# Row counts of the tiles of a two-layer graph kernel: 112, 110 and 98 against 128, 48 and 128

## Chip, cores and metric

One Trainium2 chip (trn2), all 8 cores, the same program on each with its own slice of the data. Cores 0 to 3 are one die, 4 to 7 the other. The metric is the device time of the slowest core, in microseconds (us), lower is better.

## What is computed

Two graph layers over 10,000 nodes with 128 features, all in float32. The large operand is the dense 10,000 x 10,000 matrix `adj`, 400 MB; both layers use it, the second through a nonlinear function of each element.

```python
h = item_feat @ W_item.T + b_item
b = x @ W_user.T + b_user
x = layernorm(x + relu(adj @ h + b))
msg = x @ W + B
weights = where(adj < 1.0, exp(-(1/adj - 1)**2 / 0.5), 0)
x = layernorm(x + weights @ msg)
```

## The kernel before

**Who does what.** Each core owns 1,250 output nodes (`OWN`); the other 8,750 are its `OTHERS`. Layer 1 is computed for all nodes on every core, in 9 blocks of output columns: blocks 0 to 7 are 1,024 columns wide (`WIDE`), block 8 has the 558 that are left of the 8,750. The owned 1,250 columns are accumulated beside them. So every core reads the whole of `adj`, transposed and laid out per core on the host, once.

**Tiles.** The 10,000 source nodes (the contraction) are cut into 79 tiles (`TILE`). Of `OTHERS`: 64 tiles of 128 rows, then, for the rest of 558, four of 112 and one of 110 (tiles 64 to 68). Of `OWN`: nine of 128 and a last of 98 (tiles 69 to 78). A tile's rows are the partitions of its buffer.

**Units.** `place_units` cuts the stream into 436 units. A unit of block b is two neighbouring tiles of equal row count (three in block 8) by the block's width; a unit with b None is one tile by the 1,250 owned columns, put after a given position of a block ("own unit"). Each block of 1,024 columns holds 41 stream units: 32 of 128x2048, two of 112x2048, one of 110x1024, four of 128x2048, then 128x1024 and 98x1024. Blocks 1 to 7 have 8 to 10 own units each (block 1 has 8, blocks 2 and 4 have 10, the others 9).

**What one unit passes through.** SyncE (SP) issues its load into one of 7 buffers `raw` (`RAW`), in order, as soon as TensorE has finished the unit 7 back (L474 to L477). ScalarE (ACT) waits for the load and rounds it to `high` (L620; 3 buffers, `HALVES`); VectorE (DVE) writes `low = raw - high` (L783). TensorE (PE) multiplies three times, `feat_high` by `high` (L835), `feat_low` by `high` (L839), `feat_high` by `low` (L844), each in columns of at most 512 into `stream0` and `stream1`, or `first_own` and `both_own` for an own unit. Each engine goes through the units in the same fixed order (`for x in range(pl.LAST_X)`); there is no scheduler.

**Own units carry the second layer too.** Their 1,250 columns go through a chain of mask (DVE, L778), log, inverse, square and exponential (ACT, L597 to L613, DVE, L767) into one of three `weights` buffers, and are then multiplied with the messages (`apply`, L879, into `second_own` and `both_own`). Fourteen of them are needed before their messages exist: POOL stores those weights to DRAM (`early_weights`, L533) and SP reads them back at the end (L487). Three tiles are read again from `adj` (L537).

**The turn of a block.** After the last unit of a block ACT moves the sums out (L568), and adds, transposes, statistics and messages of its nodes follow over the next 20 units.

## Time and profile before

| | us |
|---|---|
| runs shown: lowest, median, highest of 3 | 1427.08, 1433.61, 1435.09 |
| the profiled execution, its time | 1420.57 |
| its span on the slowest core (core 5) | 1418.6 |
| its span on the fastest core (core 6) | 1391.9 |
| busy on core 5: PE, DVE, ACT | 1340.9, 1141.6, 1076.6 |
| share of the DMA engines on core 5: loads issued by SP | 88.1% |
| moved on core 5 | 428.60 MB |

The profile is of one execution, that of 1420.57 us. Two microseconds of it lie outside the span of core 5; it is 13.0 us below the median of the runs shown. A busy PE is one that has a matmul recorded in flight; since ends of matmuls are modelled, a short stall between two of them can be hidden in it.

### The profile page before, as it was taken

The numbers are of one execution on the slowest core, as the hardware profiler recorded it, in microseconds if no ns is written. First come the engines' busy times: TensorE is split into PE (matmuls) and PEld (weight loads), VectorE is DVE, ScalarE is ACT, GpSimd is POOL, SyncE is SP. The second block draws the span as 40 slices with busy tenths as digits, with TensorE's granted clock in tenths as the row PEclk, the third lists the DMA queues.
The fourth block names the chain that finished last, engine by engine and source line by source line (L and its number), as shares of the span: only waits on it lengthen the run. The fifth ranks groups of instructions, "written<-read, shape, count | busy, mean of one in ns | idle before, by whom it ended". The sixth has DMA issues, their size and how long they took to land.

```text
span 1418.6 us, 14945 instructions; the slowest of 8 cores (1391.9 to 1418.6 us)
## 1 busy us (share of the span) xinstructions
PE 1340.9 (95%) x5920; PEld 1040.5 (73%) x5920; DVE 1141.6 (80%) x998; ACT 1076.6 (76%) x796; POOL 23.6 (2%) x49
## 2 busy tenths in 40 slices
PE   6889798999999999989998999999999999999986
PEld 5667567777777687767876787778776777688863
DVE  4778579878987899778976898789987998798862
ACT  4566558878887888878977888788877898798841
POOL 1000000000000000000000000000000000000000
PEclk9999999999999999999999999999999999999999
DMA  8999999998999999999999899999999999997771
GB/s 268 325 295 315 265 302 332 323 296 300 344 327 305 315 330 331 331 280 321 349 303 297 295 343 331 286 329 351 330 317 287 340 334 345 276 315 241 249 228 35
DMA packets 70969, 428.60 MB, mean 302 GB/s; under 512 B 8113, under 2 KB 10003, under 8 KB 32243
## 3 DMA queue, kind: packets, MB, share of 16 engines
q1 hardware_dynamic: 65571, 408.95, 88.1%
q0 software_dynamic: 4752, 18.50, 4.4%
q8 instruction: 47, 0.77, 0.2%
q10 hardware_dynamic: 576, 0.20, 0.1%
q14 instruction: 23, 0.19, 0.0%
HBM read 419.61 MB, written 8.00 MB: 301 GB/s over the span
## 4 chain that ended last, share of the span: by engine, by line
PE 66%; DMA 22%; DVE 6%; ACT 4%; issue 3%; SPq 0%; DVEq 0%; ACTq 0%
DMA raw<-adj 22%; PE stream L844 15%; PE stream L835 15%; PE stream L839 15%; PE second_own L879 8%; DVE low L783 3%; ACT high L620 3%; PE first_own L844 2%; PE both_own L879 2%; PE first_own L839 2%; PE first_own L835 2%; DVE weights L778 1%; PE spare L902 1%; PE stream L858 1%; PE both_own L844 0%
## 5 line engine op out<-in xcount | busy, mean ns | idle before, releaser
L783 DVE TENSOR_TENSOR low<-raw,high 128x2048 fp32r<-128x2048 f32 (+5 forms) x436 | 884.4, 2044 | 228.0 <-ACT high L620 227.2
L620 ACT ACTIVATE high<-raw 128x2048 fp32r<-128x2048 f32 (+5 forms) x436 | 745.4, 1716 | 275.1 <-DMA raw<-adj 228.8
L835 PE MATMUL stream<-high,feat_high 128*128 128x512 f32 (+5 forms) x1422 | 392.7, 398 | 37.3 <-ACT high L620 35.3
L844 PE MATMUL stream<-low,feat_high 128*128 128x512 f32 (+5 forms) x1422 | 375.6, 386 | 14.4 <-DVE low L783 14.0
L839 PE MATMUL stream<-high,feat_low 128*128 128x512 f32 (+5 forms) x1422 | 371.7, 383 | 0.0
L835 PEld LDWEIGHTS stream<-high,feat_high 128*128 128x128 f32 (+3 forms) x1422 | 255.3, 190 | 100.7 <-ACT high L620 53.5
L844 PEld LDWEIGHTS stream<-low,feat_high 128*128 128x128 f32 (+3 forms) x1422 | 258.0, 190 | 84.1 <-DVE low L783 36.1
L839 PEld LDWEIGHTS stream<-high,feat_low 128*128 128x128 f32 (+3 forms) x1422 | 262.8, 190 | 52.9
L879 PE MATMUL second_own<-weights,msg 128*128 128x512 f32 (+1 forms) x268 | 126.3, 593 | 0.0
L778 DVE SCALAR_TENSOR_TENSOR weights<-raw 128x1250 f32<-128x1250 f32 (+2 forms) x76 | 110.6, 1455 | 0.7 <-PE both_own L879 0.7
L613 ACT ACTIVATE weights<-weights 128x1250 f32<-128x1250 f32 (+2 forms) x79 | 97.6, 1235 | 1.2 <-DVE weights L778 0.9
L609 ACT ACTIVATE weights<-weights 128x1250 f32<-128x1250 f32 (+2 forms) x79 | 97.6, 1235 | 0.0
L879 PEld LDWEIGHTS second_own<-weights,msg 128*128 128x128 f32 (+1 forms) x268 | 47.0, 190 | 35.1 <-issue 32.0
L844 PE MATMUL first_own<-low,feat_high 128*128 128x512 f32 (+3 forms) x158 | 51.5, 407 | 9.1 <-DVE low L783 9.1
L767 DVE SCALAR_TENSOR_TENSOR weights<-weights 128x1250 f32<-128x1250 f32 (+2 forms) x40 | 58.2, 1455 | 0.0
L600 ACT ACTIVATE weights<-weights 128x1250 f32<-128x1250 f32 (+2 forms) x40 | 49.4, 1235 | 8.1 <-DVE weights L767 8.1
L835 PE MATMUL first_own<-high,feat_high 128*128 128x512 f32 (+3 forms) x158 | 52.4, 413 | 0.3 <-ACT high L620 0.3
L839 PE MATMUL first_own<-high,feat_low 128*128 128x512 f32 (+3 forms) x158 | 50.1, 398 | 0.0
L879 PEld LDWEIGHTS both_own<-weights,msg 128*128 128x128 f32 (+1 forms) x134 | 25.5, 190 | 32.0 <-issue 32.0
L605 ACT ACTIVATE weights<-weights 128x1250 f32<-128x1250 f32 (+2 forms) x39 | 48.2, 1236 | 0.0
L597 ACT ACTIVATE weights<-weights 128x1250 f32<-128x1250 f32 (+2 forms) x39 | 48.2, 1235 | 0.0
L879 PE MATMUL both_own<-weights,msg 128*128 128x226 f32 (+1 forms) x134 | 36.5, 354 | 0.0
(121 smaller groups left out, 548.2 us busy)
## 6 DMA issues: line engine op xcount, KB each, us to landing
raw<-adj SPq DMA_DIRECT2D x288, 1024.0 KB
raw<-adj SPq DMA_DIRECT2D x73, 625.0 KB
raw<-adj SPq DMA_DIRECT2D x24, 837.0 KB
raw<-adj SPq DMA_DIRECT2D x16, 896.0 KB
early_weights<-weights POOLq DMA_DIRECT2D x9, 625.0 KB, 10.2
raw<-early_weights SPq DMA_DIRECT2D x9, 625.0 KB
x_blk<-x_t POOLq DMA_DIRECT2D x8, 512.0 KB, 11.4
raw<-adj SPq DMA_DIRECT2D x8, 512.0 KB
```

Source lines behind the costliest of these rows:

```text
L597: nc.scalar.activation(w, w, ACT.Exp, scale=-2.0).then_inc(weighted, 1)
L600: nc.scalar.activation(w, w, ACT.Exp, bias=-2.0, scale=-2.0).then_inc(weighted, 1)
L609: nc.scalar.activation(w, w, ACT.Exp, scale=-1.0).then_inc(inverted, 1)
L613: nc.scalar.activation(w, w, ACT.Ln, bias=TINY).then_inc(logged, 1)
L620: nc.scalar.activation(high[x % HALVES][0:rows, 0:cols], raw[x % RAW][0:rows, 0:cols], ACT.Copy).then_inc(high_ready, 1)
L767: nc.vector.scalar_tensor_tensor(w, w, 2.0, w, ALU.subtract, ALU.mult).then_inc(dve_squared, 1)
L778: nc.vector.scalar_tensor_tensor(w, r, 1.0, r, ALU.is_lt, ALU.mult).then_inc(masked, 1)
L783: nc.vector.tensor_tensor(low[x % RAW][0:rows, 0:cols], raw[x % RAW][0:rows, 0:cols], f32(high[x % HALVES][0:rows, 0:cols]), ALU.subtract) ...
L835: nc.tensor.matmul(acc, feat_high[0:rows, t, :], move_high[0:rows, i * wide_all + at:i * wide_all + at + wide], start=starts and i == 0, s ...
L839: nc.tensor.matmul(acc, feat_low[0:rows, t, :], move_high[0:rows, i * wide_all + at:i * wide_all + at + wide], start=False, stop=False, sk ...
L844: last = nc.tensor.matmul(acc, feat_high[0:rows, t, :], move_low[0:rows, i * wide_all + at:i * wide_all + at + wide], start=False, stop=st ...
L879: last = nc.tensor.matmul(sums_own(2, j), message(t), w[0:TILE[t], at:at + wide], start=i == 0 and j < 2, stop=i == TILES - 1, skip_group_ ...
```

## The change

Tile sizes become 128 and a remainder: `OTHERS` is 68 tiles of 128 rows and one of 46, `OWN` nine of 128 and one of 98. The count stays 79. A second list, `PAD`, gives the rows a tile takes in memory: 128, or for a remainder of at most 64 rows the next multiple of 16. The tile of 46 takes 48 rows, that of 98 takes 128. The host fills the added rows of the DRAM layout with zeros. Loads, stores of early weights, the halves (L620, L783) and the chain of weights run over `PAD` rows; matmuls keep contracting over `TILE` rows. Units join neighbours of equal `PAD`, so that tiles 77 and 78 (128 and 98 rows) become one unit. Positions of own units in a block move from 31, 36, 41 to 30, 35, 40, and one of block 0 from 41 to 39. Block 8's two column halves go from 336 and 222 to 384 and 174.

```diff
-        def rest_tiles(rest, count):
-            size = -(-rest // count // 16) * 16
-            return [size] * (count - 1) + [rest - size * (count - 1)]
+        def tiles_of(nodes):
+            return [P] * (nodes // P) + ([nodes % P] if nodes % P else [])
...
-        self.TILE = [P] * full + rest_tiles(rest, self.LAST) + [P] * own_full + rest_tiles(own_rest, own_last)
+        self.TILE = tiles_of(self.OTHERS) + tiles_of(self.OWN)
+        self.PAD = [rows if rows == P else P if rows > P // 2 else -(-rows // 16) * 16 for rows in self.TILE]
...
-        own_unit(0, 41, self.REREAD[1])
+        own_unit(0, 39, self.REREAD[1])
...
-        slots = [(b, pos) for b in range(1, last) for pos in (5, 10, 15, 20, 25, 31, 36, 41)][1:]
+        slots = [(b, pos) for b in range(1, last) for pos in (5, 10, 15, 20, 25, 30, 35, 40)][1:]
...
-                while held < most and t + held < self.TILES and self.TILE[t + held] == self.TILE[t]:
+                while held < most and t + held < self.TILES and self.PAD[t + held] == self.PAD[t]:
...
-            at += sum(self.TILE[t] for t in tiles) * (self.OWN if b is None else self.WIDTH[b])
+            at += sum(self.PAD[t] for t in tiles) * (self.OWN if b is None else self.WIDTH[b])
...
-            return TILE[tiles[0]], len(tiles) * width(x)
+            return pl.PAD[tiles[0]], len(tiles) * width(x)
...
-                            nc.tensor.matmul(acc, feat_high[0:rows, t, :], move_high[0:rows, i * wide_all + at:i * wide_all + at + wide],
+                            nc.tensor.matmul(acc, feat_high[0:TILE[t], t, :], move_high[0:TILE[t], i * wide_all + at:i * wide_all + at + wide],
...
-        units = np.empty(pl.ADJ, adj.dtype)
+        units = np.zeros(pl.ADJ, adj.dtype)
...
+            for i, t in enumerate(tiles):
+                unit[0:pl.TILE[t], i, :] = part[pl.TILE_AT[t]:pl.TILE_AT[t + 1]]
```

All other edits put `pl.PAD[t]` for `TILE[t]` as the row count of a load, a store or an elementwise operation on `raw`, `high`, `low` or `weights`. The layout grows from 400.00 MB to 401.28 MB per core (10,032 rows for 10,000).

**SP, the loads of block 1 from its middle to its end.** Each row is a load into a buffer `raw`, rows (partitions) by columns. Before:

```order
L477 DMA raw<-adj 128x2048
L477 DMA raw<-adj 112x2048 x2
L477 DMA raw<-adj 110x1024
L477 DMA raw<-adj 128x2048
L477 DMA raw<-adj 128x1250
L477 DMA raw<-adj 128x2048 x3
L477 DMA raw<-adj 128x1024
L477 DMA raw<-adj 98x1024
L477 DMA raw<-adj 128x1250
```

And in the changed kernel:

```order
L474 DMA raw<-adj 128x2048 x4
L474 DMA raw<-adj 48x1024
L474 DMA raw<-adj 128x1250
L474 DMA raw<-adj 128x2048 x5
L474 DMA raw<-adj 128x1250
```

Tiles 64 to 67 are now loaded as 128x2048, tile 68 with 48 rows, and the pair 128x1024, 98x1024 is one load.

**ACT, the end of block 1 and its turn.** `high` is the rounding of a unit, `weights` the chain of an own unit, `y` the sums moved out. Before:

```order
L620 ACTIVATE high<-raw 128x2048
L620 ACTIVATE high<-raw 128x1024
L600 ACTIVATE weights<-weights 128x1250
L620 ACTIVATE high<-raw 98x1024
L620 ACTIVATE high<-raw 128x1250
L620 ACTIVATE high<-raw 128x2048
L568 ACTIVATE y<-stream,b_user_col 128x512 x2
```

And in the changed kernel:

```order
L597 ACTIVATE weights<-weights 128x1250
L617 ACTIVATE high<-raw 128x2048
L617 ACTIVATE high<-raw 128x1250
L617 ACTIVATE high<-raw 128x2048
L565 ACTIVATE y<-stream,b_user_col 128x512 x2
```

The last stream unit of the block is one of 2,048 columns instead of two of 1,024; what follows it is the same.

## Rows read from the trace of the kernel before

**Rows 1.** The cores: span in us and mean granted TensorE clock.
```profile
core 5: 1418.6 us, clock 0.988
core 6: 1391.9 us, clock 0.992
```

**Rows 2.** The page, part 2: GB/s moved in each of 40 equal slices.
```profile
GB/s 268 325 295 315 265 302 332 323 296 300 344 327 305 315 330 331 331 280 321 349 303 297 295 343 331 286 329 351 330 317 287 340 334 345 276 315 241 249 228 35
```

**Rows 3.** The page, part 4: the chain that ended last, shares of the span by line.
```profile
DMA raw<-adj 22%; PE stream L844 15%; PE stream L835 15%; PE stream L839 15%; PE second_own L879 8%; DVE low L783 3%; ACT high L620 3%; PE first_own L844 2%; PE both_own L879 2%; PE first_own L839 2%; PE first_own L835 2%; DVE weights L778 1%; PE spare L902 1%; PE stream L858 1%; PE both_own L844 0%
```

**Rows 4.** The page, part 6: the loads of 112x2048, count, KB of one.
```profile
raw<-adj SPq DMA_DIRECT2D x16, 896.0 KB
```

**Rows 5.** Windows of core 5 in block 3: engine busy (x instructions), PEclk, DMA share, GB/s.
```profile
560.00:601.00 41.00, 41.00 (x175) 32.23 (x174) 32.29 (x17) 31.56 (x21) 0.00 (x0) 1.00 0.95 324
601.00:618.00 17.00, 15.30 (x63) 11.05 (x61) 10.87 (x6) 9.28 (x6) 0.00 (x0) 1.00 1.02 228
618.00:630.00 12.00, 10.43 (x42) 7.04 (x40) 8.37 (x6) 10.65 (x8) 0.00 (x0) 1.00 0.96 369
```

**Rows 6.** Windows of core 5 around the lone 112-row load of block 2.
```profile
430.00:436.00 6.00, 6.00 (x29) 4.98 (x28) 5.61 (x4) 4.56 (x4) 0.00 (x0) 1.00 1.02 356
436.00:442.00 6.00, 6.00 (x26) 4.38 (x25) 3.92 (x2) 3.53 (x3) 0.00 (x0) 1.00 1.00 243
442.00:448.00 6.00, 6.00 (x29) 4.97 (x27) 3.74 (x2) 6.00 (x5) 0.00 (x0) 1.00 1.00 398
```

**Rows 7.** Window of core 5, the same tiles in block 5.
```profile
910.00:922.00 12.00, 11.68 (x48) 8.45 (x47) 6.45 (x5) 6.18 (x5) 0.00 (x0) 1.00 0.99 194
```

**Rows 8.** Window of core 6, the same tiles in block 5.
```profile
893.00:905.00 12.00, 12.00 (x52) 9.33 (x51) 10.54 (x7) 9.12 (x7) 0.00 (x0) 1.00 1.00 270
```

**Rows 9.** Timeline of ACT, core 5: start, us, line, tile [idle before <-releaser].
```profile
610.48 1.91 ACT L620 ACTIVATE high<-raw 128x2048 fp32r<-128x2048 f32 x1 [4.36 <-DMA raw<-adj]
...
618.52 1.91 ACT L620 ACTIVATE high<-raw 112x2048 fp32r<-112x2048 f32 x1 [1.27 <-DMA raw<-adj]
```

**Rows 10.** Timeline of ACT, core 5: the block turns after blocks 1 and 7.
```profile
342.28 1.25 ACT L568 ACTIVATE y<-stream,b_user_col 128x512 f32<-128x512 f32 x2
...
1249.06 1.24 ACT L568 ACTIVATE y<-stream,b_user_col 128x512 f32<-128x512 f32 x2
```

**Rows 11.** Timeline of ACT, core 6: the turns after blocks 3, 4 and 5.
```profile
636.53 1.25 ACT L568 ACTIVATE y<-stream,b_user_col 128x512 f32<-128x512 f32 x2
...
784.95 1.25 ACT L568 ACTIVATE y<-stream,b_user_col 128x512 f32<-128x512 f32 x2
...
929.65 1.25 ACT L568 ACTIVATE y<-stream,b_user_col 128x512 f32<-128x512 f32 x2
```

**Rows 12.** Windows of core 5 in block 0: before its last tiles, and over them.
```profile
100.00:142.00 42.00, 39.00 (x180) 30.74 (x179) 34.25 (x26) 29.48 (x22) 3.24 (x6) 0.96 0.98 316
142.00:190.00 48.00, 38.76 (x153) 28.53 (x153) 30.00 (x20) 27.48 (x20) 0.54 (x1) 0.93 0.95 269
```

**Rows 13.** Window of core 5 in block 8, the same tiles.
```profile
1334.00:1346.00 12.00, 12.00 (x77) 10.46 (x76) 9.45 (x7) 11.11 (x13) 1.07 (x2) 1.00 0.75 240
```

**Rows 14.** Window of core 5, a longer stretch.
```profile
250.00:400.00 150.00, 148.24 (x635) 114.59 (x634) 128.64 (x105) 123.64 (x89) 1.60 (x3) 1.00 0.96 317
```

**Rows 15.** Groups of core 5 by form: xcount, busy us, mean ns of one.
```profile
L783 DVE TENSOR_TENSOR low<-raw,high 128x2048 fp32r<-128x2048 f32 x288 | 657.5, 2290 | 189.2 <-ACT high L620 188.8
...
L620 ACT ACTIVATE high<-raw 128x2048 fp32r<-128x2048 f32 x288 | 550.8, 1913 | 207.5 <-DMA raw<-adj 193.2 <-PE stream L844 12.1 <-issue 0.3
...
L839 PE MATMUL stream<-high,feat_low 128*128 128x336 f32 x73 | 21.0, 324 | 0.0
...
L839 PE MATMUL stream<-high,feat_low 128*128 128x222 f32 x73 | 19.4, 267 | 0.0
...
L783 DVE TENSOR_TENSOR low<-raw,high 128x1024 fp32r<-128x1024 f32 x8 | 9.8, 1220 | 0.0
...
L620 ACT ACTIVATE high<-raw 128x1024 fp32r<-128x1024 f32 x8 | 8.4, 1052 | 0.9 <-PE stream L844 0.9
```

More of the change, by code:

```diff
@@ L19, in __init__ @@
         self.WIDE = 2 * BANK
-        def rest_tiles(rest, count):
-            size = -(-rest // count // 16) * 16
-            return [size] * (count - 1) + [rest - size * (count - 1)]
+        def tiles_of(nodes):
+            return [P] * (nodes // P) + ([nodes % P] if nodes % P else [])
         full = self.OTHERS // self.WIDE * (self.WIDE // P)
-        rest = self.OTHERS - full * P
-        self.LAST = -(-rest // P)
-        own_full = self.OWN // self.BANK * (BANK // P)
-        own_rest = self.OWN - own_full * P
-        own_last = -(-own_rest // P)
-        self.TILE = [P] * full + rest_tiles(rest, self.LAST) + [P] * own_full + rest_tiles(own_rest, own_last)
+        self.TILE = tiles_of(self.OTHERS) + tiles_of(self.OWN)
+        self.PAD = [rows if rows == P else P if rows > P // 2 else -(-rows // 16) * 16 for rows in self.TILE]
         self.TILES = len(self.TILE)
+        self.LAST = len(tiles_of(self.OTHERS)) - full
         self.TILE_AT = [sum(self.TILE[:t]) for t in range(self.TILES + 1)]
@@ L536, in _ @@
                     wait_weights_free(pool, u)
-                    pool.dma_start(weights[slot][0:TILE[t], :], adj_of(pl.unit_of_own[t])).then_inc(weights_loaded[slot], 16)
+                    pool.dma_start(weights[slot][0:pl.PAD[t], :], adj_of(pl.unit_of_own[t])).then_inc(weights_loaded[slot], 16)
         @block.scalar
@@ L593, in _ @@
                 for u in pl.stage("w_exp", x):
-                    w = weights[u % WBUFS][0:TILE[pl.uses[u][1]], :]
+                    w = weights[u % WBUFS][0:pl.PAD[pl.uses[u][1]], :]
                     if squared_by_act(u):
@@ L602, in _ @@
                     if squared_by_act(u):
-                        w = weights[u % WBUFS][0:TILE[pl.uses[u][1]], :]
+                        w = weights[u % WBUFS][0:pl.PAD[pl.uses[u][1]], :]
                         act.wait_ge(inverted, u + 1)
@@ L606, in _ @@
                 for u in pl.stage("w_invert", x):
-                    w = weights[u % WBUFS][0:TILE[pl.uses[u][1]], :]
+                    w = weights[u % WBUFS][0:pl.PAD[pl.uses[u][1]], :]
                     act.wait_ge(logged, u + 1)
@@ L610, in _ @@
                 for u in pl.stage("w_log", x):
-                    w = weights[u % WBUFS][0:TILE[pl.uses[u][1]], :]
+                    w = weights[u % WBUFS][0:pl.PAD[pl.uses[u][1]], :]
                     act.wait_ge(masked, u + 1)
@@ L764, in _ @@
                     if not squared_by_act(u):
-                        w = weights[u % WBUFS][0:TILE[pl.uses[u][1]], :]
+                        w = weights[u % WBUFS][0:pl.PAD[pl.uses[u][1]], :]
                         dve.wait_ge(inverted, u + 1)
@@ L769, in _ @@
                     kind, t, _ = pl.uses[u]
-                    w = weights[u % WBUFS][0:TILE[t], :]
+                    w = weights[u % WBUFS][0:pl.PAD[t], :]
                     if kind == "reread":
@@ L776, in _ @@
                         wait_weights_free(dve, u)
-                        r = raw[x % RAW][0:TILE[t], 0:OWN]
+                        r = raw[x % RAW][0:pl.PAD[t], 0:OWN]
                     nc.vector.scalar_tensor_tensor(w, r, 1.0, r, ALU.is_lt, ALU.mult).then_inc(masked, 1)
@@ L823, in _ @@
                     b, tiles = pl.units[x]
-                    rows, wide_all = TILE[tiles[0]], width(x)
+                    wide_all = width(x)
                     starts = x == (pl.first_own_unit if b is None else pl.block_start[b])
@@ L838, in _ @@
                         for acc, at, wide in pieces(x):
-                            nc.tensor.matmul(acc, feat_low[0:rows, t, :], move_high[0:rows, i * wide_all + at:i * wide_all + at + wide],
+                            nc.tensor.matmul(acc, feat_low[0:TILE[t], t, :], move_high[0:TILE[t], i * wide_all + at:i * wide_all + at + wide],
                                              start=False, stop=False, skip_group_check=b is None)
@@ L843, in _ @@
                         for acc, at, wide in pieces(x):
-                            last = nc.tensor.matmul(acc, feat_high[0:rows, t, :], move_low[0:rows, i * wide_all + at:i * wide_all + at + wide],
+                            last = nc.tensor.matmul(acc, feat_high[0:TILE[t], t, :], move_low[0:TILE[t], i * wide_all + at:i * wide_all + at + wide],
                                                     start=False, stop=stops and i == len(tiles) - 1, skip_group_check=b is None)
@@ L955 @@
         parts = [adj[nodes[at:at + wide]][:, nodes].T for at, wide in columns]
-        units = np.empty(pl.ADJ, adj.dtype)
+        units = np.zeros(pl.ADJ, adj.dtype)
         for (b, tiles), at in zip(pl.units, pl.offset):
             part = parts[-1 if b is None else b]
-            rows, count, first = pl.TILE[tiles[0]], len(tiles), pl.TILE_AT[tiles[0]]
-            wide = part.shape[1]
+            rows, count, wide = pl.PAD[tiles[0]], len(tiles), part.shape[1]
             unit = units[at:at + rows * count * wide].reshape(rows, count, wide)
-            unit[:] = part[first:first + rows * count].reshape(count, rows, wide).transpose(1, 0, 2)
+            for i, t in enumerate(tiles):
+                unit[0:pl.TILE[t], i, :] = part[pl.TILE_AT[t]:pl.TILE_AT[t + 1]]
         in_maps.append({"adj": units, "x_t": np.ascontiguousarray(x[nodes].T),
```

4 lines of the change are left out of this document (2 added, 2 removed).

## The prediction

> **What bounds the kernel now.** I read the cores first. All run at one clock, 0.988 and 0.992 of full speed, yet the slowest has a span 26.7 us longer than the fastest, for the same program [rows 1]. So time is lost to something other than work. The GB/s of the 40 slices come next: they should be flat, since every block reads the same bytes, but they dip in the fifth slice, and again about once a block [rows 2]. The chain of waits names the loads of `adj` for 22% of the span and stream matmuls for most of the rest [rows 3]: PE and loads are nearly level, and the chain jumps to the loads where they are late.
>
> The windows show where. In block 3 core 5 moves 324 GB/s for 41 us with PE busy all the time; then 228 GB/s for 17 us, with PE busy 15.30 of 17; then 369 GB/s while PE is still catching up, busy 10.43 of 12 [rows 5]. The slow stretch starts where the loads of tiles 64 to 68 are next in SP's queue, the 112-row and 110-row ones. There are 16 loads of 112x2048, two in each of blocks 0 to 7 [rows 4]. The same tiles dip to 194 GB/s in block 5 [rows 7]. In all of these the DMA share is 0.99 or more: the queues aren't empty, the bytes pass more slowly.
>
> Is it the row count, or the place in the block? One piece of the trace separates them. In the middle of block 2 a single own unit of 112x1250 stands among loads of 128 rows. Around it the core moves 356 and then 398 GB/s, over it 243 [rows 6]. So 112 rows alone are enough, at a place where nothing else is special. I take the row count as the cause.
>
> How it reaches PE: a load is issued only once PE has finished the unit seven back, so the loads are never far ahead, and a slow stretch of 17 us outlasts their lead. ACT waits 4.36 us and 1.27 us for loads in the slow stretch [rows 9], and PE behind it. A core that arrives there with its buffers fuller loses nothing: core 6 moves only 270 GB/s in block 5 and PE is busy 12.00 of 12 [rows 8]. That explains the spread of the spans.
>
> **The change, part by part, on core 5.**
>
> Blocks 2 to 7. The turn of a block marks its end. Core 5 takes 1249.06 - 342.28 = 906.8 us for these six [rows 10]. Core 6, not waiting, takes 144.7 us for block 5, with 9 own units, and 148.4 for block 4, with 10 [rows 11]. Two of the six have 10 own units, four have 9: 2 x 148.4 + 4 x 144.7 = 875.6 us without waits. The difference is 31.1 us, and I take all of it: the change leaves the number of matmuls and their columns alone, so the wait-free time stays.
>
> Block 0. Before its last tiles the core moves 316 GB/s, over them 269 for 48 us, with PE idle for 9.2 us [rows 12]. 48 x 269 / 316 = 40.9, so the loads end 7.1 us earlier. The turn lies in that stretch too, where PE may wait for other things: I take 6, between 3 and 7.
>
> Block 1 has the same tiles, but its waits may come partly from the start of the block. A block's mean loss is 31.1 / 6 = 5.2; I take 3, between 0 and 5.
>
> Block 8 dips as well, to 240 GB/s, but PE is busy 12.00 of 12: nothing [rows 13].
>
> Added bytes: 401.28 for 400.00 MB of `adj`, and 30 rows of 5,000 bytes, out and back, for the one early tile: 1.6 MB, at 317 GB/s [rows 14] 5.0 us of loading. Below it is nothing, above it is 5.0. I take nothing, since after a dip the same core reaches 369 and 398 GB/s [rows 5, 6] where a steady block asks for 317 [rows 14]. If that room were gone, all 5.0 would show.
>
> The 48-row load, 8 times in the stream. Its 197 KB take 0.5 us at 398 GB/s; at worst it holds the queue as long as 128 rows of 1,024 columns at 243 GB/s [rows 6], 524 KB in 2.2 us. I take 0.5, nearest to the loads that also have a row count of 16 times a whole number with nothing slow seen, the 128-row ones; but 112 is such a number too, so this is the least sure term, and 8 x 1.7 = 14 us stays in the range. 
>
> Units: 436 become 427. One ACT step of 2,048 columns takes 1.91 us against twice 1.05, one DVE step 2.29 against twice 1.22 [rows 15]. That frees 0.19 and 0.15 us a block on engines that wait for loads: nothing. What it costs at the turn is a rival below. Positions of own units shift by a unit with the shorter block: nothing, the chain behind each stays the same number of units away.
>
> Block 8's halves: 336 and 222 columns become 384 and 174. Their records are 324 and 267 ns, 0.5 ns a column [rows 15]. What one gains the other loses, unless the short one can't get shorter: then 48 x 0.5 = 24 ns on each of 79 x 3 matmuls, 5.7 us. I take nothing, and keep the 5.7.
>
> **The sum.** 31 + 6 + 3 = 40 us off core 5: span 1418.6 - 40 = 1378.6. The metric is the slowest of eight. Core 6 loses little in blocks 2 to 7, and with 9 off for blocks 0 and 1 would stand at 1391.9 - 9 = 1382.9, an upper value, as some of its other blocks may wait too. So all cores draw together near 1379 to 1383; I take 1382. With the 2 us outside the span the profiled execution would be 1384, against 1420.6. The runs shown have a median 13.0 us above that execution; carried over, **1397**.
>
> **Rivals.**
> 1. *The 48-row loads make a dip of their own.* For it: they are the one new shape, and 112 was a multiple of 16 too. Against it: they hold 0.2 MB of a block's 47. Price 14 us: 1411. A partly kept dip, as PE then waits for something just behind, comes out near it.
> 2. *The waits of the other runs go too.* If the 13 us between the profiled execution and the median are the same stalls, they vanish as well: 1384.
> 3. *The dip belongs to the place, or to the neighbour core's traffic, and not to the rows.* Against it stands the lone load [rows 6]; for it, that a core can dip with no loss [rows 8]. Then only bytes are added: 1434 + 0 to 5, about 1437.
> 4. *The turn becomes the bound, slower.* The last stream unit of each of 8 blocks has 2,048 columns and not 1,024, so from its landing to its last product ACT and DVE take (1.91 - 1.05) + (2.29 - 1.22) = 1.93 us longer [rows 15]. This decides where PE is already waiting for that landing, that is if loads stay late up to the turn, so mostly with rival 3: 1434 + 5 + 8 x 1.93 = 1454.
>
> **How the numbers follow.** A measurement of this kernel can tell about 0.5% from no change, 7 us: 1426 to 1441 is the same. Forecast 0.65; rival 1 0.15, rival 2 0.05, rival 3 0.10, rival 4 0.05. So faster 0.85, same 0.10, slower 0.05. The forecast's own bounds are 1384 and 1397 + 5 + 5.7 = 1408, with 6 more for a smaller gain in blocks 0 and 1: 1414. For the range I go down to 1376, rival 2 with blocks 0 and 1 at their upper gains and luck among the cores, and up to 1424, rival 1 with the unknown costs of bytes and halves on top. That leaves out rivals 3 and 4.
>
> **What would show it.** Right: 12 us windows over tiles 64 to 68 at 300 GB/s or more; 144 to 146 us between turns for blocks with 9 own units, on all cores; spans of the cores within 10 us; PE idle time before L835 for ACT L620 in blocks 2 to 7 nearly gone; block 0 about 6 us shorter; block 8 as long as before. Wrong: windows still near 220 GB/s (rival 3); a short dip just at the 48-row load with waits of a microsecond or two behind it (rival 1); PE waiting at the last stream unit of each block (rival 4); or windows flat and blocks no shorter, which would mean that the waits were never the loads'.

## The result, and the profile after

The changed kernel takes 1409.8 us (median of 4 runs, 1406.63 to 1411.67), the kernel before on the same chip 1433.21 (1427.08 to 1435.09, 4 runs): a ratio of 0.985, with a 95% interval of 0.981 to 0.990. It is faster by some 23 us, 1.5%, where 37 us were forecast. Its profiled execution took 1411.04 us. Of the executions reported below, one of E3 had the cores of one die at a granted clock of 0.87 to 0.89 and took 1494.95 us; it is left out of E3's numbers.

The cores of the changed kernel: span in us and mean granted clock, for [rows 1].

```profile
core 0: 1403.9 us, clock 0.988
core 1: 1408.3 us, clock 0.987
...
core 3: 1386.1 us, clock 0.987
...
core 5: 1405.5 us, clock 0.991
core 6: 1385.6 us, clock 0.987
```

At nearly one clock (0.986 to 0.991 over the eight cores) the spans still differ by 22.7 us. Waits are left, and they differ from core to core.

The page of the changed kernel, which is that of its slowest core, core 1: GB/s in 40 slices, the chain that ended last, and of the costliest groups ACT's rounding (busy, mean ns, idle time ahead of it and what ended it).

```profile
GB/s 269 331 313 310 307 330 335 308 321 331 332 315 329 329 329 311 330 319 333 319 321 302 331 326 314 329 328 326 315 326 328 329 316 334 329 285 224 273 157 19
...
DMA raw<-adj 30%; PE stream L841 13%; PE stream L832 12%; PE stream L836 12%; PE second_own L876 7%; DVE low L780 5%; ACT high L617 3%; PE first_own L841 2%; DVE weights L775 2%; PE both_own L876 2%; PE first_own L832 1%; PE first_own L836 1%; PE stream L855 1%; PE spare L899 1%; DVE weights L764 0%
...
L617 ACT ACTIVATE high<-raw 128x2048 fp32r<-128x2048 f32 (+2 forms) x427 | 742.5, 1746 | 252.5 <-DMA raw<-adj 225.1
```

The slices 2 to 35 read 302 to 335, where [rows 2] went from 265 to 351: the line has become flat, and its peaks went with its dips. The loads' share of the chain went up, from 22% on core 5 [rows 3] to 30% on core 1: with the dips gone, the loads are still what ends the waits.

Windows of core 5 of the changed kernel (engines busy, PEclk, DMA share, GB/s): tiles 64 to 68 in blocks 3, 5 and 6, then the end of block 0, then the long stretch. They answer to [rows 5, 7, 12, 14].

```profile
586.00:598.00 12.00, 12.00 (x52) 9.22 (x52) 8.83 (x6) 8.39 (x6) 0.00 (x0) 1.00 1.00 337
889.00:901.00 12.00, 12.00 (x52) 9.22 (x51) 10.46 (x6) 9.30 (x7) 0.00 (x0) 1.00 0.99 336
1036.00:1048.00 12.00, 11.60 (x50) 8.78 (x49) 9.62 (x6) 9.25 (x7) 0.00 (x0) 1.00 0.98 321
142.00:190.00 48.00, 41.20 (x166) 29.81 (x165) 35.88 (x23) 31.67 (x22) 1.08 (x2) 0.94 0.97 314
250.00:400.00 150.00, 149.86 (x648) 117.31 (x647) 128.77 (x99) 123.79 (x88) 1.06 (x2) 1.00 0.98 327
```

228 and 194 GB/s over those tiles have become 337 and 336, and the end of block 0 went from 269 to 314. Block 6 shows what is left: 321 GB/s at a share of 0.98, nothing slow about the loads, and yet PE is busy 11.60 of 12.

Timeline of ACT, core 5, changed kernel: the turns of blocks 0, 1, 7 and 8, for [rows 10].

```profile
184.90 1.25 ACT L565 ACTIVATE y<-stream,b_user_col 128x512 f32<-128x512 f32 x2
...
329.01 1.27 ACT L565 ACTIVATE y<-stream,b_user_col 128x512 f32<-128x512 f32 x2 [0.81 <-PE stream L841]
...
1226.37 1.27 ACT L565 ACTIVATE y<-stream,b_user_col 128x512 f32<-128x512 f32 x2 [1.12 <-PE stream L841]
...
1350.22 0.88 ACT L565 ACTIVATE x_blk<-stream,b_user_col 128x384 f32<-128x384 f32 x2 [8.27 <-PE stream L841]
```

And those of the kernel before that the prediction did not show, of blocks 0 and 8:

```profile
192.26 1.25 ACT L568 ACTIVATE y<-stream,b_user_col 128x512 f32<-128x512 f32 x2
...
1370.22 0.88 ACT L568 ACTIVATE x_blk<-stream,b_user_col 128x336 f32<-128x336 f32 x2 [8.67 <-PE stream L844]
```

Differences of these starts, and the span's end, give where each microsecond of core 5 went. The last column is the range over all eight cores, the kernel before first:

| us | before | changed | difference | all cores |
|---|---|---|---|---|
| up to the turn of block 0 | 192.3 | 184.9 | -7.4 | 190 to 197; 183 to 187 |
| block 1 | 150.0 | 144.1 | -5.9 | 148 to 153; 142 to 145 |
| blocks 2 to 7 | 906.8 | 897.4 | -9.4 | 880 to 907; 879 to 898 |
| block 8 | 121.2 | 123.9 | +2.7 | 120 to 122; 124 to 125 |
| behind the turn of block 8 | 48.4 | 55.3 | +6.9 | 48 to 48.4; 55 to 56.4 |
| span | 1418.6 | 1405.5 | -13.1 | |

Three things were not forecast so: blocks 2 to 7 gave 9 us and not 31, block 8 takes 3 to 4 us more, and the end behind it 7 to 8 us more, on every core alike.

Two cautions on the 9 us. Core 5 was the slowest core before; over the eight cores the mean of blocks 2 to 7 goes from 894 to 889 us only. And the profiled execution of before was 13 us below its median, that of the changed kernel 1 us above, so this pair shows less than the medians do (9.5 us for 23.4).

PE's idle time for ACT's rounding, core 5, all blocks (us in total, times, longest), before and changed:

```profile
PE stream L835 <- ACT high L620: 35.3, 33, 5.0
...
PE stream L832 <- ACT high L617: 15.2, 14, 4.3
```

It is halved and not gone.

**The end, read closely.** Timeline of PE, core 5, changed kernel, at the last products of block 8:

```profile
1349.73 0.46 PE L841 MATMUL stream<-low,feat_high 98*128 98x384 f32 x2
1354.33 3.75 PE L876 MATMUL second_own<-raw,msg 128*128 128x512 f32 x4 [4.15 <-issue]
```

The window of core 5 there (PEclk is the number ahead of the last two):

```profile
1352.00:1358.00 6.00, 3.67 (x5) 1.63 (x6) 3.60 (x10) 0.23 (x1) 0.00 (x0) 0.50 0.44 141
```

And DVE:

```profile
1350.84 0.81 DVE L693 TENSOR_TENSOR x_blk<-x_blk,feat 128x384 f32<-128x384 f32 x2 [6.44 <-ACT x_blk L565]
1351.56 1.12 DVE L756 SCALAR_TENSOR_TENSOR msg<-spare,n_rstd,b_msg_bc 128x128 f32<-128x128 f32 x4
1352.60 1.63 DVE L756 SCALAR_TENSOR_TENSOR msg<-first_own,n_rstd,b_msg_bc 128x128 f32<-128x128 f32 x6
```

PE stands still for 4.15 us, and its first group of four afterwards takes 3.75 us, at the lower of the two clock levels, where such a group takes 1.88 at the upper one (E4 below). What it waits for is `msg`, the messages of the own nodes: DVE's last of them ends at 1352.60 + 1.63 = 1354.23, and PE starts at 1354.33. DVE was idle for 6.44 us before it wrote them: it waited for block 8's sums, as the block's `add` stands ahead of the messages in its order. That is the planner's doing. Own messages have their place 11 units behind the last own unit (`own_message=11`, L152 before). Before, that was unit 424 + 11 = 435, the last of the stream. Block 8 now has 10 stream units behind the last own unit and not 11, since its tiles 63 to 67, now of equal rows, fill two units and not three; so the place is 416 + 11 = 427, which is the `end_x` where block 8's `sums` and `add` stand first.

**Block 8, read closely.** PE, core 5, with three tiles of one operand per unit: two rows of the changed kernel,

```profile
1334.99 1.03 PE L841 MATMUL stream<-low,feat_high 128*128 128x384 f32 x6
1335.86 1.03 PE L832 MATMUL stream<-high,feat_high 128*128 128x384 f32 x6
```

and two of the kernel before,

```profile
1365.21 0.96 PE L839 MATMUL stream<-high,feat_low 128*128 128x336 f32 x6
1366.02 0.96 PE L844 MATMUL stream<-low,feat_high 128*128 128x336 f32 x6
```

From start to start, three pairs of 384 and 174 columns take 0.87 us, three of 336 and 222 take 0.81: 20 ns more a pair for the same 558 columns, and 79 x 3 x 20 ns = 4.7 us over block 8.

### The profile page after: what moved, and what is told of

It reads as the page before. It is cut to its first block, busy times and chain, and to the rows that moved or that the text cites. A ratio compares the mean times of both kernels' runs of the same rounds, so it can differ in the third digit from the quotient of the medians.

```text
span 1408.3 us, 14909 instructions; the slowest of 8 cores (1385.6 to 1408.3 us)
## 1 busy us (share of the span) xinstructions
PE 1346.0 (96%) x5920; PEld 1042.4 (74%) x5920; DVE 1140.8 (81%) x989; ACT 1074.6 (76%) x787; POOL 23.4 (2%) x49
## 4 chain that ended last, share of the span: by engine, by line
PE 54%; DMA 30%; DVE 9%; ACT 4%; issue 3%; SPq 0%; DVEq 0%; ACTq 0%
DMA raw<-adj 30%; PE stream L841 13%; PE stream L832 12%; PE stream L836 12%; PE second_own L876 7%; DVE low L780 5%; ACT high L617 3%; PE first_own L841 2%; DVE weights L775 2%; PE both_own L876 2%; PE first_own L832 1%; PE first_own L836 1%; PE stream L855 1%; PE spare L899 1%; DVE weights L764 0%
## 5 line engine op out<-in xcount | busy, mean ns | idle before, releaser
L780 DVE TENSOR_TENSOR low<-raw,high 128x2048 fp32r<-128x2048 f32 (+2 forms) x427 | 884.0, 2083 | 207.9 <-ACT high L617 207.0
L617 ACT ACTIVATE high<-raw 128x2048 fp32r<-128x2048 f32 (+2 forms) x427 | 742.5, 1746 | 252.5 <-DMA raw<-adj 225.1
L832 PE MATMUL stream<-high,feat_high 128*128 128x512 f32 (+4 forms) x1422 | 389.3, 396 | 18.1 <-ACT high L617 13.0
L841 PE MATMUL stream<-low,feat_high 128*128 128x512 f32 (+4 forms) x1422 | 376.1, 387 | 13.0 <-DVE low L780 12.6
L836 PE MATMUL stream<-high,feat_low 128*128 128x512 f32 (+4 forms) x1422 | 369.8, 383 | 0.0
L841 PEld LDWEIGHTS stream<-low,feat_high 128*128 128x128 f32 (+2 forms) x1422 | 258.0, 190 | 82.2 <-DVE low L780 34.4
L832 PEld LDWEIGHTS stream<-high,feat_high 128*128 128x128 f32 (+2 forms) x1422 | 256.1, 189 | 75.8 <-ACT high L617 26.5
L836 PEld LDWEIGHTS stream<-high,feat_low 128*128 128x128 f32 (+2 forms) x1422 | 262.0, 189 | 52.3
L876 PE MATMUL second_own<-weights,msg 128*128 128x512 f32 x268 | 126.4, 594 | 0.0
L610 ACT ACTIVATE weights<-weights 128x1250 f32<-128x1250 f32 x79 | 97.4, 1234 | 1.7 <-DVE weights L775 1.4
L606 ACT ACTIVATE weights<-weights 128x1250 f32<-128x1250 f32 x79 | 97.6, 1235 | 0.0
L597 ACT ACTIVATE weights<-weights 128x1250 f32<-128x1250 f32 x40 | 49.4, 1235 | 6.2 <-DVE weights L764 6.2
L594 ACT ACTIVATE weights<-weights 128x1250 f32<-128x1250 f32 (+1 forms) x39 | 48.1, 1234 | 0.0
L602 ACT ACTIVATE weights<-weights 128x1250 f32<-128x1250 f32 (+1 forms) x39 | 48.1, 1234 | 0.0
```

The source lines that it names most:

```text
L594: nc.scalar.activation(w, w, ACT.Exp, scale=-2.0).then_inc(weighted, 1)
L597: nc.scalar.activation(w, w, ACT.Exp, bias=-2.0, scale=-2.0).then_inc(weighted, 1)
L606: nc.scalar.activation(w, w, ACT.Exp, scale=-1.0).then_inc(inverted, 1)
L610: nc.scalar.activation(w, w, ACT.Ln, bias=TINY).then_inc(logged, 1)
L617: nc.scalar.activation(high[x % HALVES][0:rows, 0:cols], raw[x % RAW][0:rows, 0:cols], ACT.Copy).then_inc(high_ready, 1)
L780: nc.vector.tensor_tensor(low[x % RAW][0:rows, 0:cols], raw[x % RAW][0:rows, 0:cols], f32(high[x % HALVES][0:rows, 0:cols]), ALU.subtract) ...
```

## Experiments

In what was expected, the letters are these. **A**: the dips come from the row count of the loads. **L**: what waits are left in blocks 2 to 7 are for loads whose rate, with eight busy cores, is about what PE asks for, so that bytes count. **Q**: own messages queued behind block 8's `add` cost the 7 us at the end. **H**: halves of 384 and 174 cost what block 8 takes more.
The experiments were made on three chips: E1 to E4 on one, E5 to E8 on a second, E9 to E12 on a third. Each ratio is to the kernel before on the same chip, which had medians of 1436.9, 1423.2 and 1421.8 us there. Two kernels are best compared on one chip.

**E1: padding alone.** The kernel before, with its 79 tiles, 436 units, places and halves, all rows of 112, 110 and 98 filled to 128:

```diff
+        self.PAD = [P] * len(self.TILE)
...
-            at += sum(self.TILE[t] for t in tiles) * (self.OWN if b is None else self.WIDTH[b])
+            at += sum(self.PAD[t] for t in tiles) * (self.OWN if b is None else self.WIDTH[b])
...
-            return TILE[tiles[0]], len(tiles) * width(x)
+            return pl.PAD[tiles[0]], len(tiles) * width(x)
```

> The kernel before with its 79 tiles, 436 units and all positions, but every tile of 112, 110 and 98 rows takes 128 rows in DRAM, in loads, halves and weights (404.48 MB of adj instead of 400.00). Theory A (the row count of a load makes the dips): the 12 us windows over tiles 64 to 68 go from 194-240 GB/s to 300 or more; blocks 0 and 1 get 6 to 9 us shorter each, as in the changed kernel; block 8 stays at 120 to 121 us and what follows it at 48.3, since nothing of the order at the end is changed; in all about 1398 to 1403 us, below the changed kernel. Rival B (the dips belong to the place in the block): windows stay near 220 GB/s and the time is before's or up to 14 us more, for 4.5 MB more at 318 GB/s.

Measured 1395.4 us, 3 us below what was expected, ratio 0.971 (0.967 to 0.976), though it reads 3.2 MB more of `adj` per core than the change does. Window of its core 5 over tiles 64 to 68 of block 5:

```profile
876.00:888.00 12.00, 12.00 (x53) 9.29 (x52) 9.86 (x6) 9.05 (x6) 0.00 (x0) 1.00 1.00 330
```

194 GB/s in the kernel before, 330 here, at the same tiles and the same place in the order. A stands. Turn of block 0 at 182 to 189 us, block 1 in 144 to 146, blocks 2 to 7 in 875 to 895, block 8 in 120.3 to 121.2 and the end in 48.1 to 48.5, as before the change. So padding alone gives the whole gain and more, and what the change adds besides it costs: the new cut at the end, as E4 and E5 show.

**E2: the change with the tile of 46 in 128 rows.**

```diff
-        self.PAD = [rows if rows == P else P if rows > P // 2 else -(-rows // 16) * 16 for rows in self.TILE]
+        self.PAD = [P] * len(self.TILE)
```

(with one condition more, so that the units stay the same).

> The changed kernel with the tile of 46 rows in 128 rows of memory instead of 48, same units and positions; 404.48 MB instead of 401.28. Theory L (what is left of the waits in blocks 2 to 7 is the loads' rate: a core gets about 328 GB/s when all run, so a block asks for as much as it gets): 3.2 MB more cost 4 to 10 us, spread over the blocks. Rival O (the waits come from own units standing close together on ACT and DVE, and loads have room): no change, within 2 us of the changed kernel. If instead the 48-row load itself were slow, this kernel would be faster than the changed one by 3 us or more.

Measured 1407.8 us, ratio 0.980 (0.974 to 0.986). The change itself was not run on this chip; E4 was, which differs from it only in the place of the own messages, at the end. Block 0 ends at 189 to 192.5 us here, at 186 to 190 in E4: the bytes cost about 3 us there. Blocks 2 to 7 take 878 to 889 here, 885 to 902 in E4. The 4 to 10 us that L forecast for 3.2 MB more did not come; these blocks got shorter.

Set beside E1, the other kernel of this chip whose loads have 128 rows throughout, E2 is 12.4 us slower, and its block 8 (124 to 125.4 us, 4 more) and its end (54.8 to 56.4, 7.5 more) account for all of it. So the new cut costs nothing ahead of block 8. Set beside E4, E2 is 5 us faster in the medians (1407.8 for 1413.1) with an end that is 7 to 8 us longer: some 13 us in favour of 128 rows, an estimate with an uncertainty near its own size, as four executions of E4 spread from 1400 to 1419. This is the sign that the expectation had set for a slow 48-row load. The first rival is not out, and E9 and E10 bear on it again.

The traces show a short dip at that load. In stretches of 3 us over all eight cores and blocks 1 to 7, the mean rate 9 to 6 us ahead of ACT's rounding of tile 68 is 310 GB/s in E4 and 343 in E2; in the next two stretches it is 322 and 327 for 338 and 316. That holds up a third of a microsecond of loads each time, 3 us in all, and PE has no wait just behind it. How more than 3 us come of it is not shown.

**E3: the change with light own loads.** Of the 1,250 columns of an own unit 128 are loaded, and its later steps read a buffer on the chip in their place:

```diff
-                sync.dma_start(raw[x % RAW][0:rows, 0:cols], adj_of(x)).then_inc(raw_loaded[x % RAW], 16)
+                take = LIGHT if pl.units[x][0] is None else cols
+                sync.dma_start(raw[x % RAW][0:rows, 0:take], adj_of(x)[:, 0:take]).then_inc(raw_loaded[x % RAW], 16)
...
```

> The changed kernel where each own unit loads only 128 of its 1,250 columns, and ACT and DVE read a stretch of feat_high of the same size in its place (mask replaced by a product of the same cost), so that every engine's work stays and 45 MB of loads fall away; the output is not that of the reference. Theory L: waits in blocks 2 to 7 vanish on all cores, blocks with 9 own units take 144.7 us and with 10 about 148.4, block 0 drops by 10 us or more; in all 20 to 40 us less than the changed kernel. Rival O: block 4 stays at 150 to 155 us and the others at 145 to 149; only block 0 gets shorter.

The profiled execution took 1377.2 us and a second run 1391.8, which gives a ratio of 0.964 (0.955 to 0.973). ACT of its core 5, the turns of blocks 1 and 7:

```profile
315.10 1.27 ACT L573 ACTIVATE y<-stream,b_user_col 128x512 f32<-128x512 f32 x2 [0.81 <-PE stream L849]
...
1188.97 1.27 ACT L573 ACTIVATE y<-stream,b_user_col 128x512 f32<-128x512 f32 x2 [1.12 <-PE stream L849]
```

873.9 us for blocks 2 to 7, and the same 873.9 on each of the eight cores, with 145.0 for a block with 9 own units and 146.8 for one with 10. The work and its order are those of the change; only loads are lighter. So the 5 to 24 us that the change has above 873.9 are waits for loads, and the new order by itself bounds nothing. That half of L is shown. The other half, that bytes set how long these waits are, is not: E2 and E10 load 3.2 MB more than E4 and E9, each beside it on the same chip, and wait less. The forecast's 875.6 for six blocks without waits is right to 2 us; its 148.4 for 10 own units still had 1.6 us of waits in it.

**E4: own messages one unit earlier.**

```diff
-                             own_message=11, own_in=12).items():
+                             own_message=10, own_in=12).items():
```

> The changed kernel with the own tiles' messages placed one unit earlier (own_message 10 units after the last own unit instead of 11). In the changed kernel PE stands still for 4.15 us before the first product of the tail, then runs at half clock. Theory Q: with one unit fewer behind the last own unit, DVE makes these messages only after the add of block 8, which waits for ACT to move out block 8's sums, so the messages come late; placed earlier the gap vanishes and the part after block 8's turn falls from about 56 us towards 48 to 52, 4 to 8 us in all. Rival W: the gap is the read-back of stored weights, nothing changes.

PE of its core 5 at the same place:

```profile
1338.76 0.53 PE L841 MATMUL stream<-low,feat_high 98*128 98x384 f32 x2 [0.28 <-DVE low L780]
1339.13 1.91 PE L876 MATMUL second_own<-raw,msg 128*128 128x512 f32 x4
...
1341.25 1.88 PE L876 MATMUL second_own<-raw,msg 128*128 128x512 f32 x4
```

The 4.15 us of standing still and the slow clock behind them are gone, and the end takes 48.2 to 49.1 us on all cores, against 55 to 56.4: Q is shown. The kernel as a whole took 1413.1 us, ratio 0.983 (0.975 to 0.990), and the change's ratio on its own chip is 0.985: this time blocks 2 to 7 took 885 to 902. Waits in those blocks vary by more than the 7 us that were to be seen, so each part is read from its own stretch. Block 8 stays at 124.4 to 125.6 us.

**E5: the end repaired.** Messages early, and halves of 256 and 302 columns:

```diff
-        first = self.LAST - self.LAST // 2
+        first = self.LAST // 2
...
-                             own_message=11, own_in=12).items():
+                             own_message=10, own_in=12).items():
```

> The changed kernel with two repairs of its end: own_message one unit earlier (as in e4) and block 8 cut into 256 and 302 columns instead of 384 and 174. Theory H (a 174-column matmul takes as long as one of 222, so the change pays about 20 ns on each of 237 pairs): block 8 goes from 124-125 us back to 120-121; with the part behind it at 48.3 instead of 56 the kernel ends 12 us earlier than the changed one, about 1398. Rival: block 8's 4 us more come from its waits for loads or from the larger unit at its start; then block 8 stays at 124 us.

**E6: the change again**, on this chip, with no edit.

> The changed kernel as it is, on the same chip and beside the same runs of the kernel before: about 0.983 of before, 1408 us. A control for e5 and e7.

E5 took 1385.5 us, ratio 0.976 (0.971 to 0.982), E6 1390.7, ratio 0.980 (0.975 to 0.985), both below what was expected. Block 8 takes 120.2 to 121.7 us in E5 and 124 to 125 in E6, and in E4 the early messages alone left it at 124.4 or more: the cost of H is shown, 4 us. The reason that the expectation gives for it does not hold (see below). The end takes 48.2 to 49.1 against 55 to 56.4. Of these 11 us only 5 show in the medians, and the intervals overlap: blocks 2 to 7 of E5 took 875 to 891, those of E6 875 to 881. On this chip the change itself came near the forecast there. The waits of blocks 2 to 7 so differ between the two chips, 1 to 7 us here and 5 to 24 in the first profile, for one and the same kernel.

**E7: E5 with own units at 31 and 36 again.** The change moved them to 30 and 35; a bunching of loads there was a rival to L's plain rate.

```diff
-        slots = [(b, pos) for b in range(1, last) for pos in (5, 10, 15, 20, 25, 30, 35, 40)][1:]
+        slots = [(b, pos) for b in range(1, last) for pos in (5, 10, 15, 20, 25, 31, 36, 40)][1:]
```

> e5 with the own units of blocks 1 to 7 at positions 31, 36 and 40 instead of 30, 35 and 40, so that the extra own units of blocks 2 and 4 at 28 have three units behind them, as before, and not two. Theory S (own loads close together starve the stream for a moment, as ACT waits for the loads behind them): block 4 drops from about 154 to about 150 us on the slow cores, block 2 by 1 to 2, in all 3 to 6 us below e5. Rival: only the bytes count, not their order: equal to e5 within 2 us.

1384.1 us, ratio 0.976 (0.971 to 0.981): the same as E5 within 2 us in the medians. In the profiled executions blocks 2 to 7 take 875 to 882 us for 875 to 891 in E5, but that execution of E5 was 5 us above its median and this one 4 below. The 3 to 6 us that a bunching was to cost do not show in the medians; an effect smaller than their spread is not excluded.

**E8: 120 rows.** As E1, but with 120 rows in place of 112, 110 and 98.

```diff
-        self.PAD = [P] * len(self.TILE)
+        self.PAD = [rows if rows == P else 120 for rows in self.TILE]
```

One run, 1440.1 us, 17 above the median of before on that chip. Windows of core 5 over tiles 64 to 68, blocks 5 and 3:

```profile
894.00:906.00 12.00, 12.00 (x52) 9.27 (x52) 6.95 (x5) 6.53 (x5) 0.00 (x0) 1.00 1.01 214
588.00:600.00 12.00, 10.58 (x45) 7.98 (x44) 7.40 (x5) 5.52 (x4) 0.00 (x0) 1.00 0.99 217
```

The dip is back in full at 120 rows, and blocks 2 to 7 take 892 to 925 us. Eight rows short of 128 are no better than sixteen. A2 is out.

**E9 and E10: the repaired end and padding alone, on one chip.** The kernels of E5 and E1.

> e5 once more, beside e10 on one chip: which is the better version, the changed kernel with its end repaired (401.28 MB, 427 units) or the kernel before with padded rows alone (404.48 MB, 436 units)? By the parts seen so far both have block 8 at 120-121 us and 48.3 us behind it; this one has 3.2 MB less to load, mostly felt in block 0 (185 against 186-187 us) and block 1 (142 against 145). So 2 to 6 us less than e10, if the waits in blocks 2 to 7 are alike. If e10 is equal or faster, the larger last units or the denser positions cost what the bytes save.

> e1 once more beside e9, padded rows alone on the kernel before: about 0.972 of before, 2 to 6 us above e9 by the theory given there, equal or below by its rival.

E9 took 1385.1 us, ratio 0.975 (0.972 to 0.978); E10 took 1375.2 (1374.4 to 1378.1), ratio 0.968 (0.965 to 0.970), the best version of the study. Cores of E10:

```profile
core 0: 1375.0 us, clock 0.996
...
core 3: 1368.2 us, clock 0.994
```

Its slowest and fastest core are 6.8 us apart: this is how the cores look when few waits are left. Blocks 2 to 7 take 873 to 879 us on all of them; in E9 five cores take 875 to 879 and the others 883 to 890, and its slowest sets its time. Both have nearly the same end (48.2 to 49.1) and block 8. The 10 us between them are the reverse of what was expected of 3.2 MB less. The new cut is not the reason, by E1 and E2: with 128 rows throughout, the two cuts took the same time ahead of block 8. What is left between E9 and E10 is the tile of 46 rows, loaded as 48. The short dip of E2's section is here too: 318 GB/s in E9 and 348 in E10, in the same 3 us stretch. So two chips point to the 48-row load, at some 10 us; E9 with that tile in 128 rows was not run, and would settle it.

**E11: rows to the next multiple of 16.** As E1, with 110 and 98 rows in 112, and the 112 as they were.

```diff
-        self.PAD = [P] * len(self.TILE)
+        self.PAD = [-(-rows // 16) * 16 for rows in self.TILE]
```

> The kernel before with 110 and 98 rows in 112 rows of memory and nothing else. Theory K (the number of DMA engines that a load is spread over, set by a divisor of its rows, makes the dips: 110 and 98 would use fewer engines): windows over tiles 64 to 68 rise to 300 GB/s or more. Rival A1 (whatever is not 128 rows dips, as e8 with 120 rows): windows stay at 194 to 240 GB/s and the time is before's within 8 us.

One run, 1404.4 us, some 17 below the median of before on that chip and 11 below the lowest of its 11 runs there. Windows of core 5, as in E8:

```profile
882.00:894.00 12.00, 12.00 (x52) 9.32 (x51) 10.68 (x7) 9.22 (x7) 0.00 (x0) 1.00 1.01 256
583.00:595.00 12.00, 11.76 (x49) 8.48 (x47) 7.33 (x4) 6.39 (x5) 0.00 (x0) 1.00 1.00 221
```

The dips stay, at 221 and 256, but are a little shorter: in 3 us stretches over the later part of blocks 1 to 7, all cores, the rate is under 270 GB/s for 17 us a block, for 20.5 in the kernel before. Blocks 2 to 7 take 880 to 890 us. So both readings hold a part: 112 rows dip (A1), and 110 and 98 cost something of their own on top (K), more than I had put down for it. The Trainium skill (DMA: Bandwidth & Descriptors, "How many engines (k)") says that a load is shared among the largest number of engines up to 16 that divides the slowest dimension on both of its sides, here the rows; by that 112 rows use 16, 120 use 15, 110 use 11 and 98 use 14. The run agrees in that the time falls when 110 and 98 rows become 112. But if the rate went with that number alone (an estimate from the page), 112 rows would go at the full rate and 120 at 15/16 of it, and the windows show 221 and 217 GB/s for them where 128 rows have 330. The measurement decides. The evidence on K is one run against the spread of others, and is the weaker of the two.

**E12: the kernel before with own messages a unit later.** If Q is right, the kernel before must lose its 7 us in the same way, with nothing of the change in it.

```diff
-                             own_message=11, own_in=12).items():
+                             own_message=12, own_in=12).items():
```

> The kernel before with the own tiles' messages one unit later (own_message 12 units after the last own unit), which puts them behind the add of block 8 on DVE, as the change did. Theory Q: PE stands still for about 4 us ahead of the first product of the tail, loses 3 to 4 more at half clock, and the part behind block 8's turn grows from 48.3 to 55-56 us; block 8 stays at 120-121. Rival: the gap in the changed kernel comes from its larger units or its loads, then 48.3 stays.

PE of its core 5:

```profile
1378.97 0.43 PE L844 MATMUL stream<-low,feat_high 98*128 98x336 f32 x2
1383.50 3.43 PE L879 MATMUL second_own<-raw,msg 128*128 128x512 f32 x4 [4.11 <-issue]
```

One run, 1435.6 us, 14 above the median of before on that chip, of which the end explains about half. The end takes 54 to 55.6 us where it took 48.3, with the same 4.1 us of standing still and a slow group (3.43 us), and block 8 is unchanged at 120.3 to 121.2. Q is shown from both sides.

## Why the prediction was right and wrong

**Right: the row count makes the dips, and removing them is the gain.** Windows over tiles 64 to 68 came out at 321 to 337 GB/s where 300 or more was the mark, and E1 gets them with nothing but padding. The lone load of [rows 6] was the piece of the trace that told this ahead. Why such rows are slow was not forecast, and stays open.

**Right in sign and near in size: blocks 0 and 1.** 7.4 and 5.9 us on core 5 for 6 and 3 forecast, both just above their upper bound. Block 1's waits were the loads' like the others, so the discount for "the start of the block" was not due.

**Right: the wait-free length.** 875.6 us for six blocks; 873.9 in E3 on every core, 873.2 at best in E10.

**Mis-sized: "I take all of it", 31 us in blocks 2 to 7.** In the profiled execution core 5 got 9.4 of it. I had taken every wait of those blocks for a consequence of the dips. E3 shows that the rest, too, are waits for loads, and E6 and E10 that they go down to 1 to 7 us and to 5 or less on other chips. A plain limit of the rate does not explain the rest. These are blocks 2 to 7 on core 5, in the changed kernel and in E10:

```profile
329.01:1226.37 897.36, 887.88 (x3805) 686.40 (x3804) 767.73 (x595) 741.38 (x526) 7.45 (x14) 1.00 0.97 324
...
329.37:1202.60 873.23, 872.66 (x3804) 690.18 (x3804) 766.75 (x600) 740.74 (x533) 7.46 (x14) 1.00 0.99 335
```

E10 moves more bytes in less time, at 335 GB/s, with hardly a wait. Two things can be named for the difference, and their shares are not separated: the chip (the changed kernel itself has 5 to 24 us of waits on one and 1 to 7 on another), and the 48-row load (E2 beside E4, E9 beside E10). So the mechanism was right for the dips, and the term was the upper end of a range: 9 of 31 us in the first profile, while on the chip of E6 at most 7 us of waits were left to be had. Three of the signs failed with it there. Blocks with 9 own units took 145 to 150 us and not 144 to 146; the spans lay within 22.7 us and not 10 (8.9 in E6); PE's idle time for `high` was halved and not nearly gone.

**Missed: the end of the program.** The prediction says of the shift of own units that "the chain behind each stays the same number of units away", and puts down nothing. That number was the same, but what stood at the end of it was not: with one stream unit fewer in block 8, the own messages came to stand behind a step that waits for the block's last sums. 7 to 8 us on every core (E4, E12). The sign "block 8 as long as before" failed by the halves' cost, below. This is the term that failed; the order of the instructions on DVE showed it beforehand, and I had followed block 1's turn and not block 8's. The rival of a turn that becomes the bound had the right kind of mechanism at the wrong place: in E3, with its last unit of 2,048 columns, a block of 9 own units takes 145.0 us, against 144.7 with the old cut [rows 11]: 0.3 and not 1.93.

**Mis-sized: halves of 384 and 174 columns.** Taken as nothing with 5.7 us kept as a bound; they cost 4 (E5), most of the bound, but not for the reason given. In the rows, matmuls of 384 and 174 columns have records of 369 and 244 ns, for the 324 and 267 of 336 and 222 [rows 15]:

```profile
L836 PE MATMUL stream<-high,feat_low 128*128 128x384 f32 x77 | 24.3, 369 | 0.0
...
L836 PE MATMUL stream<-high,feat_low 128*128 128x174 f32 x77 | 18.8, 244 | 0.0
```

48 columns fewer shorten the short one by 23 ns, the 0.5 ns a column that the prediction took: it has no floor here. It is the long one that pays double, 45 ns for 48 columns more. From start to start (medians over block 8 of core 5) it is the same: from a short one to the next 80 ns for 104, 24 less, and from a long one to the next 208 ns for 165, 43 more. Why the long one pays so is not shown.

**Probably undersized: the loads of 48 rows.** Taken at 0.5 us each, no more than their bytes, with 14 us kept as the upper price and as rival 1. A short dip is there at each of them, worth some 3 us in all, and on two chips the kernels with this load took some 10 us more than those with 128 rows throughout (E2 beside E4, E9 beside E10). The second figure is not explained by the first, and no run isolates it, so rival 1 stays open as a part of the result; that its 1411 us lie near the 1409.8 measured is no proof, as 11 us of those came from the end and the halves. In the port rule that the prediction drew on (the Trainium skill, SBUF — State Buffer, "Door 1: The DMA port swizzle") fewer ports mean less bandwidth; the traces agree in direction, 310 GB/s for 343 over 3 us.

**Held: the added bytes.** They cost nothing that shows in blocks 1 to 7 (E1, E2, E10), and about 3 us in block 0 for the 4 MB of E2, where PE waits for loads anyway: a part of the change's 1.6 MB will be felt there too.

**Mistaken: carrying over 13.0 us.** The profiled execution of before was below all its timed runs, that of the change was not: 1411.0 against a median of 1409.8. The offset went, as rival 2 supposed; whether the same stalls made it was not measured. Without the carry-over, and with the terms as they turned out, 1420.6 - 13.1 = 1407.5 would have been close for core 5; core 1 ended 2.8 us later. The profiled execution was forecast at 1384 and took 1411, 27 us too low; the offset was put 14 us too high (13 for -1). The two errors have opposite signs and half cancelled. That 1397 lies 13 us from the result is partly luck.

## What to carry to other kernels

Look at the row counts of bulk loads before anything else: where a window falls from 320 to 200 GB/s with the DMA share at 1, fill the rows with zeros to 128, even at 1% more bytes, and the small remainder with them unless a run shows that it costs nothing. Make that change alone; a new cut of the tiles also moves every place that is counted in units from some other unit, and each such place must be followed to the end of the program, where a step can slip behind one that waits. Not every wait near a dip need go with it, so price the gain as a range from nothing to all. And compare a variant only with kernels of the same chip: E2 beside the change on the other chip (1407.8 for 1409.8 us) makes the 48-row load look harmless, E2 beside E4 does not.

## What was unexpected of the hardware

- Loads of 120 rows are as slow as those of 112: 214 to 217 GB/s over 12 us (E8), against 330 for 128 rows at the same place (E1), with the DMA share at 0.99 to 1.01 in both. Why full rows go faster stays open.
- With all cores loading and no long dips, a core moved 324 GB/s at a share of 0.97 over six blocks of the changed kernel and 335 at 0.99 in E10, so what a core gets is no fixed rate; the 369 and 398 of [rows 5, 6] come just behind a dip.
- Loads of 48 rows between full ones: the mean rate falls to 310 GB/s for 3 us (E4), where it is 343 with the same tile in 128 rows (E2).
- After PE stood still at the end of block 8, for 4.15 us, its granted clock read 0.50, the lower of its two levels (1.2 GHz for 2.4), and the first group of four matmuls took 3.75 us for 1.88.
- One kernel's waits differ between chips: blocks 2 to 7 of the change took 879 to 898 us on one and 875 to 881 on another.
